# Moving the output projection and the conv planes in TensorE's order

## The diff under test

In TensorE's step, the output projection of gate job g moves from the end of its step to the next step, behind the transposes of job g+1; the last one of the loop comes after the last step. Both conv planes now come between the gate projection and the x projection in every step; before, the first (in the last step both) came ahead of the gate projection. In ScalarE's step, the normalization of the next x job moves ahead of tanh, the early row copies behind tanh, and both silus of a step stand together behind those, in every step.

```diff
                         turn(ps_g, xn_g, g_turned)
+                        if not (n == 2 and s == 0):
+                            project_out(gg - 1, [sg[:, k, :] for k in range(KH)])
                     if x and has_x(n, s):
...
                         turn(turned_x(gate), x_tile(gx, e), x_turned)
-                    if conv:
-                        conv_plane(n, 1 - par, s, e, 0)
-                    if conv and s == PER_UNIT - 1:
-                        conv_plane(n, 1 - par, s, e, 1)
                     if gate:
                         pe.wait_ge(g_evac, finished(gg))
                         project(ps_g, xt_g, D, g_proj)
-                    if conv and s < PER_UNIT - 1:
+                    if conv:
+                        conv_plane(n, 1 - par, s, e, 0)
                         conv_plane(n, 1 - par, s, e, 1)
                     if x and has_x(n, s):
...
                         project(ps_x, xt_x, 0, x_proj)
-                    if gate:
-                        project_out(gg, [sg[:, k, :] for k in range(KH)])
 
                 run_steps(step)
+                if n == UNITS - 1:
+                    project_out(TAIL - 1, [sg[:, k, :] for k in range(KH)])
```

```diff
                         ins.then_inc(x_evac, 1)
+                    if x and has_x(n, s, 1):
+                        norm_x(gx + 1, 1 - e)
                     if conv and s == HALF and (not static or n >= 1):
...
-                    if conv and s > 0:
-                        silu(n, 1 - par, s - 1, 1)
-                    if conv:
-                        for c in EARLY.get(s, ()):
-                            copy_rows(n, 1 - par, c, scan)
-                    if conv and s == PER_UNIT - 1:
-                        silu(n, 1 - par, s, 0)
-                        silu(n, 1 - par, s, 1)
                     if gate:
...
                         ins.then_inc(g_act, 1)
-                    if conv and s < PER_UNIT - 1:
+                    if conv:
+                        for c in EARLY.get(s, ()):
+                            copy_rows(n, 1 - par, c, scan)
+                    if conv:
                         silu(n, 1 - par, s, 0)
-                    if x and has_x(n, s, 1):
-                        norm_x(gx + 1, 1 - e)
+                        silu(n, 1 - par, s, 1)
                     if gate and not (static and n == 2 and fixed and s == 0):
                         store_out(gg - 1, (s - 1) % 3)
```

## The program it belongs to

```python
h = layernorm(x) * ln_g + ln_b
x_in, gate = split(h @ w_in + b_in, 2)          # 256 -> 2 x 256
gate = sigmoid(gate)
u = silu(depthwise_conv3x3(x_in) + conv_b)
# scan: r = cumsum(u*b / a_pow) * a_pow * c + u*d, forward and backward, averaged,
# over the rows (L = H*W) and over the columns of u; y = mean of the two
y = 0.5 * (bid(row order of u) + bid(column order of u))
out = x + (y * gate) @ w_out + b_out
```

## Where the time went without the edit

| what | value |
|---|---|
| time, median of 3 | 3064.63 us (3063.11 to 3065.91) |
| profiled execution: its own time | 3066.35 us |
| profiled execution: span | 3064.6 us |
| TensorE matmul busy | 2777.9 us (91%) |
| VectorE busy | 2777.4 us (91%) |
| ScalarE busy | 1865.1 us (61%) |
| GpSimd busy | 1208.1 us (39%) |
| mean granted TensorE clock | 0.977 |
| 600 to 1000 us of the span: TensorE, VectorE busy | 389.47 us, 388.05 us of 400 |

### One profiled run, no edit

The page is one execution under the profiler, slowest core; times in us unless marked ns, Lnnn a source line. Parts: engine busy times, 40 slices in busy tenths (PEclk is TensorE's granted clock), DMA queues, the critical chain, the costliest instruction groups (busy, mean ns, idle before and its releaser), DMA issues.

```text
span 3064.6 us, 48566 instructions
## 1 busy us (share of the span) xinstructions
PE 2777.9 (91%) x17480; PEld 1632.1 (53%) x17480; DVE 2777.4 (91%) x3280; ACT 1865.1 (61%) x3226; POOL 1208.1 (39%) x1157
## 2 busy tenths in 40 slices
PE   4987667999999999999999999999999998976599
PEld 2443324555555555655555565555555555544377
DVE  8559999999999999999999999999999999999833
ACT  6654536575766767585766767576766755353354
POOL 4325555353635444363535345364535520000000
PEclk9999998999999999999999999999999999999899
DMA  5977878989898998989899998989899997965521
GB/s 157 315 192 198 225 214 228 286 248 305 241 297 246 293 278 254 292 241 313 243 288 264 280 275 251 295 244 307 250 277 271 271 283 223 270 172 170 187 97 67
DMA packets 417583, 751.36 MB, mean 245 GB/s; under 512 B 41664, under 2 KB 281792, under 8 KB 417344
## 3 DMA queue, kind: packets, MB, share of 16 engines
q1 hardware_dynamic: 391920, 681.39, 77.4%
q10 hardware_dynamic: 25424, 66.86, 5.5%
HBM read 520.83 MB, written 227.28 MB: 244 GB/s over the span
## 4 chain that ended last, share of the span: by engine, by line
PE 29%; issue 26%; DVE 20%; POOL 17%; DMA 5%; ACT 2%; SPq 1%; POOLq 0%; DVEq 0%; ACTq 0%
PE ps_o L598 8%; PE ps_c L586 7%; PE ps_g L565 6%; POOL ln_x L926 5%; PE ps_x L565 4%; DVE hs L1118 4%; POOL lt L921 3%; DMA xg<-in_x_dram 3%; POOL ln_x L928 3%; POOL lt L922 3%; DVE hs L1081 3%; DVE hs L1100 2%; DVE slot L1120 2%; DVE slot L1081 2%; PE ps_x L559 2%
## 5 line engine op out<-in xcount | busy, mean ns | idle before, releaser
L586 PE MATMUL ps_c<-cb,wc 128*32 128x380 f32 (+1 forms) x9216 | 833.9, 498 | 24.2 <-ACT slot L734 17.5
L921 POOL TENSOR_SCALAR lt<-mv 128x3 f32<-128x3 f32 x192 | 214.4, 1117 | 1272.5 <-DVE mv L1063 1272.5
L598 PE MATMUL ps_o<-w_out_sb,sg 128*128 128x256 f32 x2016 | 550.4, 405 | 0.0
L565 PE MATMUL ps_g<-xt_g,w_in_sb 128*128 128x384 f32 x1440 | 511.4, 498 | 19.0 <-ACT xt_g L772 17.6
L586 PEld LDWEIGHTS ps_c<-cb,wc 128*32 128x32 f32 x9216 | 267.6, 111 | 475.9 <-issue 436.0
L565 PE MATMUL ps_x<-xt_x,w_in_sb 128*128 128x384 f32 x1424 | 505.9, 498 | 0.0
L598 PEld LDWEIGHTS ps_o<-w_out_sb,sg 128*128 128x128 f32 x2016 | 439.6, 258 | 72.4 <-issue 30.4
L797 ACT ACTIVATE ps_g<-ps_g,more 128x384 f32<-128x384 f32 x336 | 172.5, 552 | 380.5 <-PE ps_g L565 380.5
L565 PEld LDWEIGHTS ps_g<-xt_g,w_in_sb 128*128 128x128 f32 x1440 | 259.6, 189 | 262.4 <-issue 93.5
L772 ACT ACTIVATE xt_g<-ps_g,cols 128x384 f32<-128x384 f32 x336 | 206.7, 666 | 301.9 <-PE ps_g L559 301.4
L565 PEld LDWEIGHTS ps_x<-xt_x,w_in_sb 128*128 128x128 f32 x1424 | 257.8, 190 | 240.7 <-issue 96.7
(11 more groups left out here) (117 smaller groups left out, 4064.3 us busy)
## 6 DMA issues: line engine op xcount, KB each, us to landing
cb<-xin_scratch SPq DMA_DIRECT2D x768, 192.0 KB, 5.4
tab<-ratio_scratch SPq DMA_DIRECT2D x384, 384.0 KB, 5.1
xg<-in_x_dram SPq DMA_DIRECT2D x183, 384.0 KB, 6.2
xa<-in_x_dram SPq DMA_DIRECT2D x180, 384.0 KB, 5.1
xin_scratch<-xs SPq DMA_DIRECT2D x178, 384.0 KB, 5.8
scan_scratch<-slot SPq DMA_DIRECT2D x84, 768.0 KB, 7.9
sg<-scan_scratch SPq DMA_DIRECT2D x168, 384.0 KB, 4.3
out_dram<-xg ACTq DMA_DIRECT2D x168, 384.0 KB, 5.0
```

The source lines that it names most:

```text
L565: ins = pe.matmul(ps_t[:, j, 0:JOB], w_in_sb[:, k, first + j * P:first + (j + 1) * P], src[:, k, :], start=(k == 0), stop=(k == KH - 1))
L586: ins = pe.matmul(acc[b][WIDE * g:WIDE * (g + 1), :, lo:hi], wc[:, j, g, dw + 1, b, :], cb[e][:, g, :, lo + dw:hi + dw], start=(dw == 0), ...
L598: ins = pe.matmul(o, parts[k].rearrange("c (p i) -> c i p", i=TILES)[:, t, :], w_out_sb[:, k, :], start=False, stop=(k == KH - 1))
L921: pool.tensor_scalar(lt[:, 0, :], mv[:, :, 1], 1.0, LN_EPS, ALU.mult, ALU.add).then_inc(ln_step, 1)
```

## Expected

The prediction took TensorE to bound most of the kernel, with VectorE nearly as full. Its sum was 3064.6 + 30 (period starts) - 12 (gate product's wait) = 3083 us, range 3040 to 3115.

## Measured

The edit cost 4.2% of the run time.

The changed kernel took 3193.53 us (median of 4 runs, 3185.37 to 3208.63) against 3065.27 us of the kernel before beside it: 128 us more, a ratio of 1.0422 (95% interval 1.0404 to 1.0440). The profiled execution took 3196.76 us, its span is 3195.0 us; the mean granted clock of TensorE was 0.955, 0.977 before.

The account below looks back on a forecast made before the run.

Parts of the forecast that it names:

- The first cause it named: TensorE's next gate transposes are wanted one output projection earlier, at least 2.8 us, while ScalarE's normalization of that tile doesn't come earlier.
- the quiet step: Step without a scan restart: normalization ends at 1530.61 us, x projection at 1530.95 us; nothing left, no loss in the sum.
- The load's hold: ScalarE's normalization of the gate tile waits for a load behind VectorE's scan, so it doesn't come earlier; no size of its own.
- The start of a period: Where the scan starts anew: 3.6 instead of 1.1 us after the normalization, 2.5 us more, twelve periods, +30 us.
- The gain counted: TensorE's gate product wait, 10.0 us per 1000 us, partly goes: 12 of some 20 us in 2,100 us.

## Afterwards

### Why the prediction missed the size

The prediction said slower, to 3083 us at most 3115; measured were 3193.5 us, 128 us more than before instead of 18.

- The first cause it named, that the gate transposes now come one output projection earlier and the normalized tile doesn't, is right, and so is the direction. TensorE's wait for the tile rose from 24.9 to 224.6 us, and moving the output projection alone made the kernel before 105 us slower.
- The step that failed is the quiet step. The prediction saw that no margin was left there (normalization ending at 1530.61 us, x projection at 1530.95 us) and counted zero, as if the load's time were given. It isn't: the sync engine issues the load of the next gate tile behind the sg load, which waits for the output projection, and that now waits for the tile. So the tile's lateness makes the next tile late, step by step. The changed kernel's loop takes 13.96 us in a good step, 16.42 us in a bad one and 15.20 us on average, while TensorE's own work in a step of the new order takes 13.76 us (from gate transposes to gate transposes without a wait, so in 100 of 143 steps once the load is issued ahead). The twelve periods with x jobs grew by 108 us, 0.75 us in each of their 144 steps. With the tile's load alone issued ahead of the sg load, the changed kernel took 3084.1 us instead of 3193.5 us, and its twelve periods were as long as before (2076 against 2081 us). The same load issued ahead in the kernel before gave only 20 us. The loop through the sync engine is the main cause.
- The load's hold was put down to VectorE's scan, for which the scan table's load ahead of it waits. In the changed kernel it mostly was not that: in 90 of 135 steps the load was issued 2.35 us or less behind the sg load, and what the other distances have above 2.29 us adds up to 28.4 us. (In the kernel before more stood between: 2.35 us or less in 6 of 142 steps.) With the load ahead of the scan's table load only, 50 of the 128 us stayed, 31 of them in the twelve periods. The Trainium skill, DMA: Bandwidth & Descriptors, Anatomy of one DMA — SWDGE (gpsimd) path, says that a wait of a DMA for a semaphore is spent on the sequencer that issues it and not in the DMA engines. The trace agrees for the sync engine's queue: in the changed kernel its sg load waits 622.8 us in all for the output projection (500 to 2,560 us), and the xg load, which has no use for the output projection, starts 2.29 us (median) behind it.
- The start of a period was the one loss in the sum, 2.5 us in each of twelve periods, 30 us. At that place, the second gate transposes of a period, TensorE's waits added up to 23.0 us in the changed kernel and 15.2 us before, so 8 us more. Ahead of all other gate transposes of these periods (but the very first) they added up to 0.3 us before and 127.9 us after, in 88 places: these are the steps that were counted at zero. The 2.5 us also count the gate transposes twice: they lie within the 1.08 us before the x transposes already (1565.13 to 1566.00 us), so the term was one output projection, 2.8 us.
- The gain counted, 12 us from the gate product's wait, brought nothing visible. That wait is gone in the middle of the changed kernel, but the loop sets the pace, and the time comes back as the wait for the tile. Another gain was not counted and is hidden in the same way: a step of TensorE without a wait takes 13.76 us in the new order and 14.09 us in the old one, some 48 us in 144 such steps (an estimate, 144 times 0.33 us). It shows only with the load issued ahead.
- Two costs were not in the sum. Behind some of its waits TensorE is slower: after a wait of 2.59 us the transposes and the output projection ran at a granted clock of 0.68, a mix of the two levels of 1.2 and 2.4 GHz, and took 5.40 us; without it, at 1.00, 3.80 us. After a wait of 1.71 us, which ended at 1132.63 us, the clock stayed at 1.00. The first row below is the slow stretch, the second the other one (us; busy us of each engine and instructions; clock; DMA share; GB/s):

```profile
1619.00:1624.40 5.40, 5.40 (x22) 4.28 (x23) 1.70 (x1) 2.10 (x4) 1.93 (x4) 0.68 0.76 166
1634.50:1638.30 3.80, 3.80 (x22) 3.50 (x22) 3.80 (x3) 2.18 (x4) 3.64 (x3) 1.00 1.03 321
```

  The Trainium skill, TensorE: Matmul & The Clock Gate, HAM oscillation, describes this: a wait for data between short pieces of matmul work throttles the array, and the next piece starts slow. The two stretches agree, with 0.68 behind the wait and 1.00 without, and the slow piece here lies inside the loop. The second cost is the last two periods, which have no x jobs and where VectorE sets the pace: 317.5 us instead of 295.0, as its residual now waits for an output projection that stands behind the gate transposes. With the load issued ahead and the old order there, the kernel took 3066.1 us, a ratio of 1.0000 (0.9988 to 1.0012) to the kernel before.
- What stays open: the kernel before took 3042.5 us with the load issued ahead, so the new orders still cost 24 us beside that, even with the old order in the last two periods. The traces of these two kernels place this loss. In the first seven steps of a period the new order is the faster one (13.76 us a step against 14.09 us and more), but its ninth step takes 17.67 us against 14.71 us on average. TensorE waits for the tile 70.9 us in 15 places, nearly all of them in the ninth to eleventh step of a period (11.1 us in one place in the kernel before with the load ahead; both between 500 and 2,560 us). ScalarE waits 91.4 us for GpSimd's LayerNorm numbers (30.4), on which its normalization of the x job, and now tanh and the gate tile behind it, hang. These numbers come late there: the first GpSimd instruction for them took 2.77 us where it met VectorE's additions of one kind (`hs` + `u_col`, 33 cases) and 0.81 us elsewhere (medians). That ScalarE's order is what makes this lateness cost time was not tried in a run of its own.

### What to carry to other kernels

Before an instruction is moved behind a wait, follow what its own end releases, through the queues that issue loads too: an issuing queue works in order, as the sync engine's did here, so a load that needs nothing of that instruction may still stand behind one that does, and the move can close a loop. A margin read as zero in a steady step isn't a cost of zero: compare the length of the loop that the new order closes with the length of the step, and count the difference in every step. If a move closes such a loop, first try the load that stands behind the wrong wait in another place of its queue.

### What was not expected of the hardware

One load of 384 KB issued 0.67 us earlier in each step gave 80 us, because it stood on the loop. Four output matmuls of TensorE took 1.80 to 1.92 us, in the first two of three groups, after waits of 2.59 us and of 3.80 us, and 1.09 us otherwise, also after a wait of 1.71 us, so a wait of 2.59 us cost another 1.6 us behind it (5.40 against 3.80 us). A GpSimd instruction on 128x3 numbers took 2.77 us instead of 0.81 us (medians) while VectorE added two tiles of 128x768.
